# Attention values and softmax sums from one fp32 product, divided tokens-first between two block transposes on VectorE

### Which function is being tuned?

```python
def _L0_xcond_ref(x_q, x_kv, t_vec, Wq, bq, Wkv, bkv, Wp, bp, ...):
    nh, dh = 16, H // 16
    xq = _ada_ln(x_q, t_vec, Wss_q, bss_q)
    xkv = _ada_ln(x_kv, t_vec, Wss_kv, bss_kv)
    q = (xq @ Wq + bq).reshape(B, Lq, nh, dh)
    kv = (xkv @ Wkv + bkv).reshape(B, Lkv, 2, nh, dh)
    k, v = kv[:, :, 0], kv[:, :, 1]
    scores = jnp.einsum('bqhd,bkhd->bhqk', q, k) / jnp.sqrt(jnp.float32(dh))
    attn = jax.nn.softmax(scores, axis=-1)
    out = jnp.einsum('bhqk,bkhd->bqhd', attn, v).reshape(B, Lq, H)
    return x_q + (out @ Wp + bp)
...
x = _L0_xcond_ref(x, ctx_1024, cond_1024, ...)
x = _L1_xcond_ref(x, cond_1024, ctx_1024, ...)
```

### What does the change do?

Each head now has 32 columns in `vs`: 16 of values and 16 of the constant 64 (the memset of `vs` writes it, and the values go over columns 0 to 15 of each 32). One product of a head so gives 16 rows of values and 16 rows of its sum. The even heads of a group land in columns 0 to 255 of the bank (`pvn`), the odd ones in columns 256 to 511 (`pvd`). The separate product of sums and its constants `ones2` are gone. VectorE reads the bank with a transpose by 32 x 32 blocks into SBUF, which puts tokens along partitions, takes the reciprocal of one sum per head and token, multiplies the values by it, and transposes the packed result back. The two intermediate tiles lie in `xn`, so that a wait for the transposes of `xn` of the pair after is added.

```diff
-        ones2 = sb("ones2", [P, 2, QD])
+        rden = sb("rden", [P, LQ // QD, 2])
+        heads, normed = xn[:, 0:2, :].rearrange("p t f -> p (t f)"), xn[:, 2, :]
...
-            nc.vector.memset(vs[:, :, :, :], 0.0).then_inc(setup_ev, 1)
-            nc.vector.memset(ones2[:, :, :], 0.0).then_inc(setup_ev, 1)
+            nc.vector.memset(vs[:, :, :, :], SW).then_inc(setup_ev, 1)
...
-            nc.vector.memset(ones2[:, 0, 0:DH], SW).then_inc(setup_ev, 1)
-            nc.vector.memset(ones2[:, 1, DH:QD], SW).then_inc(setup_ev, 1)
...
-                    own = vs[0:NK, j % 2, b * NP2:(b + 1) * NP2, :].rearrange("k g (a c) -> k g a c", a=4)[:, :, 0:4:3, :]
+                    own = vs[0:NK, j % 2, b * NP2:(b + 1) * NP2, :].rearrange("k g (a c) -> k g a c", a=4)[:, :, 0:4:2, :]
...
             def normalise(j, g):
...
                 due(dve, d_ql, following(j), 1, 1)
-                nc.vector.reciprocal(x32[:, b, tokens], PVB[g][:, LQ:]).then_inc(d_rd, 1)
+                due(dve, pe_tr1, following(j), KD, KD)
+                nc.vector.transpose(heads, PVB[g][:, :]).then_inc(d_hd, 1)
+                due(dve, d_hd, j, 4, g + 1)
+                by_head = heads.rearrange("p (e n c) -> p n e c", e=2, c=QD)
+                nc.vector.reciprocal(rden[:, :, :], by_head[:, :, :, DH]).then_inc(d_rd, 1)
                 due(dve, d_rd, j, 4, g + 1)
-                nc.vector.tensor_tensor(x32[:, b, tokens], PVB[g][:, 0:LQ], x32[:, b, tokens], ALU.mult).then_inc(d_ao, 1)
+                if g:
+                    due(dve, d_ao, j, 4, g)
+                nc.vector.tensor_tensor(normed.rearrange("p (n e c) -> p n e c", e=2, c=DH), by_head[:, :, :, 0:DH],
+                                        rden[:, :, :].unsqueeze(3).to_broadcast([P, LQ // QD, 2, DH]), ALU.mult)\
+                         .then_inc(d_an, 1)
+                due(dve, d_an, j, 4, g + 1)
+                nc.vector.transpose(x32[:, b, tokens], normed).then_inc(d_ao, 1)
...
+            def head_products(j, g, e):
+                b, t = g // KD, g % KD
+                for r in range(4):
+                    mm = nc.tensor.matmul(PVB[g][QD * r:QD * r + QD, e * LQ:(e + 1) * LQ],
+                                          vs[0:NK, j % 2, b * NP2 + 4 * t + r, e * QD:(e + 1) * QD],
+                                          probs[0:NK, slot(j, 4 * g + r), e, :], start=True, stop=True)
+                return mm
+
             def values(j, g):
...
-                for e in range(2):
-                    for r in range(4):
-                        mm = nc.tensor.matmul(PVB[g][QD * r:QD * r + QD, 0:LQ],
-                                              vs[0:NK, j % 2, b * NP2 + 4 * t + r, e * QD:(e + 1) * QD],
-                                              probs[0:NK, slot(j, 4 * g + r), e, :], start=e == 0, stop=e == 1)
-                mm.then_inc(pe_num, 1)
-
-            def sums(j, g):
-                for e in range(2):
-                    for r in range(4):
-                        mm = nc.tensor.matmul(PVB[g][QD * r:QD * r + QD, LQ:], ones2[0:NK, e, :],
-                                              probs[0:NK, slot(j, 4 * g + r), e, :], start=e == 0, stop=e == 1)
-                mm.then_inc(pe_pv, 1)
+                head_products(j, g, 0).then_inc(pe_num, 1)
+
+            def values_odd(j, g):
+                head_products(j, g, 1).then_inc(pe_pv, 1)
```

More of the change, by code:

```diff
@@ L203, in program @@
         LD_SMALL = 16 * 15
-        MEMSETS = 7
+        MEMSETS = 4
         SETUP_DVE = 2 + len(plain) + 2
@@ L220, in program @@
                                     "nx", "nxh", "e2", "wh", "rex", "vw", "th", "hh", "gth", "base", "xk"))
-        (d_par, d_st, d_mv, d_kvl, d_ctl, d_kl, d_v, d_q, d_gl, d_ql, d_mx, d_rd, d_ao, d_aol, d_x1,
+        (d_par, d_st, d_mv, d_kvl, d_ctl, d_kl, d_v, d_q, d_gl, d_ql, d_mx, d_hd, d_rd, d_an, d_ao, d_aol, d_x1,
          d_st2, d_mv2, d_xn2, d_nxl, d_nm, d_nms, d_rl, d_ei, d_w, d_wl, d_lg, d_pr, d_vw, d_h, d_gp, d_acc, d_un, d_rs) = (
             sem("d_" + n) for n in ("par", "st", "mv", "kvl", "ctl", "kl", "v", "q", "gl", "ql", "mx",
-                                    "rd", "ao", "aol", "x1", "st2", "mv2", "xn2", "nxl", "nm", "nms", "rl", "ei", "w",
+                                    "hd", "rd", "an", "ao", "aol", "x1", "st2", "mv2", "xn2", "nxl", "nm", "nms", "rl", "ei", "w",
                                     "wl", "lg", "pr", "vw", "h", "gp", "acc", "un", "rs"))
@@ L773, in _ @@
             nc.vector.memset(mv[:, :, :], 1.0).then_inc(setup_ev, 1)
-            nc.vector.memset(vs[:, :, :, :], 0.0).then_inc(setup_ev, 1)
-            nc.vector.memset(ones2[:, :, :], 0.0).then_inc(setup_ev, 1)
+            nc.vector.memset(vs[:, :, :, :], SW).then_inc(setup_ev, 1)
             nc.vector.memset(wt[96:P, 0, :], 1.0).then_inc(setup_ev, 1)
             nc.vector.memset(wt[96:P, 1, :], 0.0).then_inc(setup_ev, 1)
-            dve.wait_ge(setup_ev, 5)
-            nc.vector.memset(ones2[:, 0, 0:DH], SW).then_inc(setup_ev, 1)
-            nc.vector.memset(ones2[:, 1, DH:QD], SW).then_inc(setup_ev, 1)
             dve.wait_ge(const_ok, 2)
@@ L1228, in key_scores @@
                 mm.then_inc(pe_st, 1)
+            def head_products(j, g, e):
[5 more added lines that the diff above has]
+                return mm
             def values(j, g):
-                b, t = g // KD, g % KD
                 due(pe, d_q, following(j), KD, KD)
@@ L1335, in _ @@
             all_turns(pe, {"tr1": tr1, "trc": trc, "ctr": ctr, "kv": kv, "g": fold_keys, "q": q, "mxs": row_scores, "mt": maxima,
-                           "st": key_scores, "pvn": values, "pvd": sums, "wp": project, "vw": keys_ev, "tr2": tr2, "sc2": scores2,
+                           "st": key_scores, "pvn": values, "pvd": values_odd, "wp": project, "vw": keys_ev, "tr2": tr2, "sc2": scores2,
                            "wtr": weights, "rt": router, "hid": hidden, "l2": second})
```

### What did one profiled run look like?

How to read it: one execution, slowest core, us unless ns; L and a number is a source line. 1 busy time by engine, 2 the same in 40 slices (tenths; PEclk the granted TensorE clock), 3 DMA queues, 4 the chain that set the end, 5 groups by cost and what they waited for, 6 DMA issues and landing times.

```text
span 1535.9 us, 30741 instructions
## 1 busy us (share of the span) xinstructions
PE 1445.0 (94%) x11642; PEld 1005.5 (65%) x11642; DVE 1074.0 (70%) x2147; ACT 823.6 (54%) x1656; POOL 462.0 (30%) x490
## 2 busy tenths in 40 slices
PE   5838799999999999999999999999999999998997
PEld 3525467677676767677676767677676767666665
DVE  4536668777686868777686868777686867776664
ACT  1235383746556483746556483746556384744542
POOL 1011231424142331424142332414143242413132
PEclk9858799999999999999999999999999999999999
DMA  8120102011010202011010202011010202010000
GB/s 266 51 58 8 48 6 51 18 32 38 20 47 11 59 6 51 19 32 39 20 47 11 59 5 52 18 32 38 18 49 10 61 5 52 18 32 18 1 15 14
DMA packets 70068, 55.17 MB, mean 36 GB/s; under 512 B 27456, under 2 KB 66688, under 8 KB 69920
## 3 DMA queue, kind: packets, MB, share of 16 engines
q1 hardware_dynamic: 52640, 38.81, 9.9%
q10 hardware_dynamic: 17280, 14.40, 3.3%
HBM read 23.84 MB, written 8.62 MB: 21 GB/s over the span
## 4 chain that ended last, share of the span: by engine, by line
PE 74%; DVE 13%; issue 7%; ACT 3%; SPq 2%; DMA 1%; POOL 1%; DVEq 0%; POOLq 0%; ACTq 0%
PE H L1073 28%; PE S L1073 17%; PE O L1073 6%; PE S L1225 4%; PE DN L1073 3%; PE M L1073 3%; DVE mx L931 3%; DVE h L1039 3%; DVE acc L1055 2%; PE S L1203 2%; PE M L1238 2%; DVE xn L980 1%; DVE stats L791 1%; PE M L1273 1%; PE DN L1238 1%
## 5 line engine op out<-in xcount | busy, mean ns | idle before, releaser
L541 POOL TENSOR_TENSOR hs<-h,hs 128x512 f16<-128x512 f32 x224 | 259.2, 1157 | 396.5 <-ACT hs L754 395.2
L1073 PE MATMUL H<-nx,w_n 128*128 128x512 f16 x1344 | 329.8, 381 | 3.5 <-DVE h L1039 3.5
L1039 DVE SCALAR_TENSOR_TENSOR h<-h,H 128x512 f32<-128x512 f32 x224 | 152.7, 682 | 115.6 <-ACT h L748 115.2
L1073 PEld LDWEIGHTS H<-nx,w_n 128*128 128x128 f16 x1344 | 126.5, 98 | 126.3 <-DVE h L1039 10.4
L931 DVE TENSOR_REDUCE mx<-S 128x4 f32<-128x480 f32 x256 | 155.3, 648 | 58.2 <-PE S L1203 58.0
L754 ACT ACTIVATE hs<-h 128x512 f16<-128x512 f32 x224 | 140.5, 627 | 100.1 <-DVE h L1039 98.4
L1073 PE MATMUL H<-wt,vw 121*128 121x256 f16 x1344 | 183.8, 272 | 0.0
L692 ACT ACTIVATE probs<-S 120x512 f32<-120x512 f32 x256 | 145.7, 596 | 60.6 <-PE S L1225 58.7
L1073 PEld LDWEIGHTS H<-wt,vw 121*128 121x128 f16 x1344 | 131.0, 97 | 64.8 <-issue 1.1
L707 ACT ACTIVATE vw<-S 120x512 f16<-120x512 f32 (+1 forms) x128 | 69.7, 545 | 176.6 <-PE S L1073 175.4
L1073 PE MATMUL S<-w_ev,ct 128*120 128x512 f16 (+1 forms) x768 | 161.3, 356 | 3.1
(11 more groups left out here) (256 smaller groups left out, 2209.0 us busy)
## 6 DMA issues: line engine op xcount, KB each, us to landing
qst<-feat SPq DMA_DIRECT2D x192, 64.0 KB, 2.0
xin<-in_x ACTq DMA_DIRECT2D x16, 512.0 KB, 4.5
out<-x1k SPq DMA_DIRECT2D x16, 512.0 KB, 2.9
kst<-kvx SPq DMA_DIRECT2D x384, 15.0 KB, 1.8
cin<-in_ctx ACTq DMA_DIRECT2D x16, 240.0 KB, 5.0
probs<-in_L_xcond_e_w SPq DMA_DIRECT2D x6, 512.0 KB, 9.1
hs<-in_L_xcond_e_w SPq DMA_DIRECT2D x4, 512.0 KB, 10.4
qst<-mth SPq DMA_DIRECT2D x16, 128.0 KB, 3.0
```

Source lines behind the costliest of these rows:

```text
L541: nc.gpsimd.tensor_tensor(hs[:, 1, m, :], h32[:, m % 2, :], hs[:, 0, m, :], ALU.subtract).then_inc(g_hl, 1)
L1039: nc.vector.scalar_tensor_tensor(h32[:, m % 2, :], h32[:, m % 2, :], 1.0, HB[m % 2][:, :], ALU.add, ALU.mult)\
L1073: mm = nc.tensor.matmul(bank, lhsT, rhs, start=first and n == 0, stop=last and n == len(pairs) - 1)
```

### What were the times without the change?

| | before |
|---|---|
| median of 3 runs | 1536.32 us (1534.79 to 1537.83) |
| profiled execution, its own time | 1537.75 us |
| span of its profile | 1535.9 us |
| TensorE busy | 1445.0 us (94%) |
| VectorE busy | 1074.0 us (70%) |
| ScalarE busy | 823.6 us (54%) |
| GpSimd busy | 462.0 us (30%) |
| mean granted TensorE clock | 0.972 of full |

### Did it help?

Run time went down by 2.5%.

The kernel after takes 1496.92 us (median; 1495.56 to 1501.12) against 1535.78 us for the kernel before measured beside it: a ratio of 0.9745, 95% interval 0.9731 to 0.9758, or 38.9 us less. The forecast was 1487 us. Its span in the profile is 1494.7 us.

What follows compares the result with a forecast made beforehand. TensorE was taken to bound the kernel around values and sums: 4.0 us less work a pair minus 0.9 us of waits leaves 3.1 us, x 16 = 50 us less, so 1487 us, range 1470 to 1508.

Steps and rivals of the forecast that it cites:

- The cause: Around a head group's values and sums: TensorE bounds the kernel, one of two 1.00 us passes goes, VectorE has slack.
- 1.00 us for each of 64 groups: TensorE's products of values and sums: one pass of 1.00 us remains of two, 64 us less work, all on the chain.
- the sum (3.1 x 16 = 50 us): Per pair, 4.0 us less TensorE work minus 0.9 us of waits leaves 3.1 us; over 16 pairs, 50 us gained.
- The allowance for waits: Around groups 0 to 2 of a pair: 0.9 us of TensorE's 4.0 us gain is lost to waits.
- 0.7 us turn into waiting for exponentials: Groups 1 and 2: TensorE arrives 2.0 us sooner, ScalarE idles only 1.28 us, so 0.7 us becomes waiting.
- ScalarE's idle time ahead of three exponentials: Around groups 1 and 2 of a pair: 0.24 + 0.28 + 0.76 = 1.28 us that TensorE's earlier arrival could use.
- At group 0 it allowed 0.2 us: Group 0 of a pair: 0.2 us more of waiting, behind ScalarE's and VectorE's hidden steps.
- The division: VectorE's step per group: two transposes, reciprocal and product take 1.8 us, 1.9 with gaps, against 2.17 us in the old step.
- the multiply at 0.42 us: In VectorE's new division: the product of 256 columns, estimated from a neighbouring step at 0.42 us.
- the 0.3 us that VectorE was to save: VectorE's division per group: 0.3 us saved by the new steps, counting for little because VectorE has slack there.
- The way to end slower: VectorE's fp32 block transposes at 3 us per 512 columns outrun its slack, giving about 1550 us; chance of slower 0.04.

### Why the forecast had the right cause and 10 us too much

**The cause was right.** The forecast was that TensorE sets the pace where values and sums are made, that one fp32 pass of two falls away, and that the division on VectorE matters little. The runs bear this out on both sides. With the new division but each half product done twice, so that TensorE had its old work, the kernel took 1535.16 us against 1536.04 us for the kernel before: no gain. With the new products but the old reciprocal and multiply it took 1495.01 us: all of the gain. The measured 38.9 us come from the halved fp32 products of values and sums, less the waits that the shorter passes uncovered. The traces resolve one more term: a steady pair takes 86.56 us before and 84.13 us after, 86.56 us with the new division and the old work of TensorE, and 83.96 us with the new products and the old division. The new division by itself costs 0.17 us a pair and gains nothing.

**The step that failed: 1.00 us for each of 64 groups, 64 us in all.** The forecast halved the work and took half of the time. But the new pass runs as two bursts on either side of a score unit, and a burst of four products takes 0.57 us to the next start, not 0.50; eight together take 1.00 us, sixteen together (values and sums of group 3 in the kernel before, 750.30 to 752.16) 1.86 us. These three fit 0.43 us for each round of four products and 0.14 us for each burst. Groups 0 to 2 go from two bursts of eight to two bursts of four and gain 2 x 0.43 = 0.86 us; group 3 goes from one burst of sixteen to one of eight and gains 0.86 us too. That is 3.45 us a pair as the starts read, not 4.0: 0.55 x 16 = 9 us of the 11 us by which the sum (3.1 x 16 = 50 us) overrated the gain; the waits below are the other 2.

**The allowance for waits was about right: 0.9 us a pair forecast, 1.02 us measured, split otherwise.** At groups 1 and 2 the forecast let 0.7 us turn into waiting for exponentials; it was 0.60 us. That these are so near is partly luck. The forecast counted ScalarE's idle time ahead of three exponentials, 1.28 us, which did vanish. It left out 0.76 us ahead of the exponential of score unit 9, of which 0.44 us went as well, and it left out that ScalarE would wait 0.23 and 0.27 us for VectorE's steps on hidden units. At group 0 it allowed 0.2 us, and 0.42 us was lost, since hidden unit 12 comes up 0.86 us sooner but must wait for VectorE's step on hidden unit 10. That step stands behind the low part of the query features (1.23 us) and ScalarE's copy ahead of it (1.07 us), and this chain starts at the q products and didn't get shorter. With the low part of the query features cut down, and with it another copy on ScalarE (1.04 us, of the residual, ahead of the exponentials of score units 12 to 15), the kernel after fell to 1490.13 us, while the same cuts in the kernel before left it at 1536.09 us: the waits are new, uncovered by the shorter passes. The cuts removed all of the 0.42 us, but only 0.18 of the 0.60 us. The rest may be the order of ScalarE's steps: an exponential, a tanh and an exponential stand in a row ahead of the first product behind the score units. That is read from the trace and not tested.

**The division: 1.9 us forecast, 1.94 us in two groups of four and 2.76 us in the others.** The forecast took the multiply at 0.42 us from a step that read PSUM. The new one reads both operands from SBUF, and in groups 0 and 1 it runs into GpSimd's low part of a hidden unit and takes 1.24 us. So the 0.3 us that VectorE was to save became 0.56 us more in these two groups (2.20 us before). It costs next to nothing in time: with GpSimd's step put behind the multiply all 64 multiplies took 425 ns, and the kernel 1496.54 us against 1496.92 us; a steady pair in its trace is 0.17 us shorter.

**The way to end slower didn't come.** Block transposes of fp32 several times slower than a copy would have pushed the time to 1550 us. They took 0.70 us for 512 columns from PSUM and 0.45 us for 256 from SBUF, about what other VectorE steps of that size take (0.75 us for the 512-column eviction of q). The Trainium skill, VectorE: DVE Perf Modes, The three transpose paths, says that this transpose works on 32x32 blocks only. Here that is all that the division needs, as each head's 16 values and its sum lie in one block of 32 rows.

Adding it up: 3.45 us a pair less on TensorE, 1.02 us back as waits, 2.43 x 16 = 38.9 us.

### What carries over to other kernels?

When work is taken from the bounding engine, price what is left by the burst, from start to next start in the place where it will stand, and not by the share of columns: half of the work took 57% of the time here. Then look at what the removed time was covering. Two chains that had cost nothing (cutting steps of theirs left the kernel before unchanged) took back 30% of what TensorE saved. Where the times can't tell two variants apart, compare the length of one steady pair in the traces: it showed 0.17 us of 84 here. A step whose operand moves from PSUM to SBUF may meet GpSimd; look at its shortest and longest duration and not at the mean, and act on it only if that engine is waited for.

### What did the runs show of the hardware?

- A VectorE multiply with both operands in SBUF takes 0.43 us alone and 1.23 to 1.24 us when a GpSimd subtract on SBUF started just before it: it ends 0.28 us after GpSimd's step does. The multiply of the kernel before, with one operand in PSUM, never took over 0.43 us, though 29 of the 64 started while such a GpSimd step ran (one at 738.51 us, with GpSimd's step of 737.54 to 738.70 us). The Trainium skill, SBUF — State Buffer, SBUF: two separate sides, describes a shared port pair that one of the two holds for its whole instruction when VectorE has two SBUF inputs and GpSimd reads SBUF; this trace agrees, with all 64 multiplies at 425 ns once the two no longer ran at once. The blocked multiply ended 0.28 us after GpSimd's step and not 0.43 us, its length alone.
- fp32 products of 32 output rows, four of them side by side over 256 columns, cost 0.43 us a round and 0.14 us more a burst (0.57, 1.00 and 1.86 us from start to next start for one, two and four rounds).
- Block transposes of fp32 ran at the pace of a plain VectorE pass: 0.70 us for 128x512 out of PSUM, 0.45 us for 128x256 within SBUF. A reciprocal fell from 1.75 us for 256 columns to 0.25 us for 16.
